# The experts' chosen tokens laid over 128 partitions, four a row, in a one-core image kernel

**Profiler page.** The page is one execution under the profiler, slowest core; times in us unless marked ns, Lnnn a source line. Parts: engine busy times, 40 slices in busy tenths (PEclk is TensorE's granted clock), DMA queues, the critical chain, the costliest instruction groups (busy, mean ns, idle before and its releaser), DMA issues. The chain is left out here.

```text
span 2944.8 us, 76038 instructions
## 1 busy us (share of the span) xinstructions
PE 2745.0 (93%) x17607; PEld 2309.1 (78%) x17607; DVE 2501.7 (85%) x7434; ACT 1955.3 (66%) x4347; POOL 1611.2 (55%) x3823
## 2 busy tenths in 40 slices
PE   6999999999999579999999899999999999999945
PEld 4777777777777479999999888888888888888813
DVE  5999999999999457777777699999999999999943
ACT  4999999999999445555555446666666666666630
POOL 4777777777777200000000068777777777777851
PEclk9999999999999789999999999999999999999957
DMA  4999999999999989999999599999999999999937
GB/s 121 276 317 314 318 324 314 315 314 316 315 318 323 276 340 359 371 361 364 357 354 356 223 328 274 274 266 271 271 269 271 266 270 272 270 270 270 294 132 263
DMA packets 916816, 867.04 MB, mean 294 GB/s; under 512 B 26055, under 2 KB 814029, under 8 KB 904461
## 3 DMA queue, kind: packets, MB, share of 16 engines
q1 hardware_dynamic: 865036, 790.22, 85.9%
q10 hardware_dynamic: 51200, 75.51, 6.8%
q0 software_dynamic: 512, 0.53, 0.1%
HBM read 487.99 MB, written 377.75 MB: 294 GB/s over the span
## 5 line engine op out<-in xcount | busy, mean ns | idle before, releaser
L458 DVE SCALAR_TENSOR_TENSOR stage<-ps_w,mask_T,gates 128x256 f32 (+1 forms) x1152 | 501.9, 479 | 71.0 <-ACT gates L565 56.0
L667 DVE TENSOR_TENSOR lo<-raw,hi 128x1152 fp32r<-128x1152 f32 x256 | 336.2, 1355 | 203.3 <-ACT hi L635 131.9
L526 PE MATMUL ps_w<-w_hi,xT_hi 128*128 128x512 f32 x1152 | 506.3, 440 | 0.4 <-DVE xT_lo L445 0.4
L635 ACT ACTIVATE hi<-raw 128x1152 fp32r (+1 forms) x256 | 304.8, 1241 | 283.8 <-PE ps_p L703 233.6
L527 PE MATMUL ps_w<-w_lo,xT_hi 128*128 128x512 f32 x1152 | 455.5, 395 | 0.0
L528 PE MATMUL ps_w<-w_hi,xT_lo 128*128 128x512 f32 x1152 | 455.3, 395 | 0.0
L565 ACT ACTIVATE gates<-ps_w 128x256 f32<-128x256 f32 x1152 | 403.4, 382 | 75.6 <-PE ps_w L528 57.0
L699 PE MATMUL ps_p<-hi 128*128 128x384 f32 x1152 | 392.5, 341 | 63.4 <-DVE lo L667 59.8
L852 POOL TENSOR_TENSOR x<-branch,x 128x384 f32<-128x384 f32 x384 | 376.9, 1003 | 130.8 <-DVE branch L1072 109.9
L997 ACT ACTIVATE gates<-ps_g 128x384 f32<-128x384 f32 x384 | 189.0, 492 | 349.0 <-PE ps_g L937 347.7
L550 ACT ACTIVATE xn<-xin,small 128x128 f32<-128x128 f32 x960 | 409.1, 490 | 9.9 <-POOL small L493 9.9
(11 more groups left out here) (196 smaller groups left out, 5841.8 us busy)
## 6 DMA issues: line engine op xcount, KB each, us to landing
sides_scratch<-stage SPq DMA_DIRECT2D x144, 1024.0 KB, 7.4
raw<-sides_scratch SPq DMA_DIRECT2D x96, 1536.0 KB, 8.4
xin<-in_x_dram SPq DMA_DIRECT2D x192, 384.0 KB, 5.1
normal_scratch<-xn SPq DMA_DIRECT2D x192, 384.0 KB, 6.8
product_scratch<-prod ACTq DMA_DIRECT2D x128, 576.0 KB, 8.4
prodT<-product_scratch SPq DMA_DIRECT2D x192, 384.0 KB, 4.0
xn<-normal_scratch SPq DMA_DIRECT2D x192, 384.0 KB, 3.5
x<-in_x_dram SPq DMA_DIRECT2D x192, 384.0 KB, 4.7
```

Of the source, the lines that this page charges most:

```text
L458: dve.scalar_tensor_tensor(stage[:, bass.ds(buf, 1), t, :, :, ii // 2, :, ii % 2].rearrange("p b s g c -> p (b s g) c"), ps_w[tile][:, 0:2 ...
L526: pe.matmul(dst[:], hi[:, at], w_hi[:], start=True, stop=False)
```

**Timings so far.**

| what | before |
|---|---|
| time, median of 3 runs | 2940.11 us (2937.95 to 2941.96) |
| profiled execution, its own time | 2946.54 us |
| its span in the trace | 2944.8 us |
| mean granted TensorE clock | 0.971 |
| PE / DVE / ACT / POOL busy | 2745.0 / 2501.7 / 1955.3 / 1611.2 us |
| instructions | 76038 |
| first transfer of the experts' stage issued | 2844.73 us |

**Computes.**

```python
def _L0_ffn_ref(x, gate_w, gate_b, weight1, weight2):     # x: layer-normalised tokens
    B, S, D, E, H, O, K = (512, 2048, 128, 64, 512, 128, 8)
    logits = jnp.einsum('bsd,ed->bse', x, gate_w) + gate_b
    probs = jax.nn.softmax(logits, axis=1)                # over the tokens
    vals, idx = jax.lax.top_k(probs.transpose(0, 2, 1), K)
    topv = vals.transpose(0, 2, 1)
    flat_idx = idx.transpose(0, 2, 1).reshape(Bn, K * E)
    gathered = jnp.take_along_axis(x, flat_idx[:, :, None], axis=1).reshape(Bn, K, E, Dn)
    pooled = jnp.einsum('bked,bke->bed', gathered, topv)
    h = jnp.concatenate([pooled.transpose(1, 0, 2), ones], axis=-1)
    h = jax.nn.gelu(jnp.einsum('ebd,edh->ebh', h, weight1), approximate=False)
    h = jnp.concatenate([h, ones], axis=-1)
    out = jnp.einsum('ebh,eho->ebo', h, weight2).transpose(1, 0, 2)
    weighted = jnp.einsum('beo,bke->bkeo', out, topv).reshape(Bn, K * E, O)
    outputs = jnp.zeros((Bn, Sn, O), dtype=x.dtype)
    return outputs.at[jnp.arange(Bn)[:, None], flat_idx].add(weighted)

t = t + _L0_ffn_ref(_ln_t(t), ...)
```

**Change tried.** The experts' candidate lists are loaded twice, into rows 0 to 63 (by SyncE, as before) and into rows 64 to 127 (by ScalarE's queue). Row e and row 64 + e belong to the same expert: the first takes its token places 0 to 3, the second 4 to 7. Each search, gather, record operation, comparison and scatter then has 128 rows and there are four of them instead of eight. The weighted sums of the two rows are added by the product that also turns them (`fold`), and the expert outputs are laid out twice (`spot`). `ones`, `lower`, `diag` and `idx_bc` grow to 128 x 128 per place.

```diff
+    KH = K // 2
...
-        place = sb("place", [E, NC2])
-        v8 = sb("v8", [E, K])
-        p8 = sb("p8", [E, K], U32)
...
+        place = sb("place", [P, NC2])
+        v8 = sb("v8", [P, K])
+        p8 = sb("p8", [P, K], U32)
+        v8h = sb("v8h", [P, KH])
+        p8h = sb("p8h", [P, KH], U32)
+        fold = sb("fold", [P, E])
+        junk = sb("junk4", [P, NC2])
+        p8f = sb("p8f", [P, KH])
...
+        xg = sb("xg", [P, KH, C])
+        xgn = sb("xgn", [P, KH, C])
...
-        sel = [old[:].rearrange("e h g k -> e (h g k)")[:, 0:K * E].rearrange("e (k a) -> e k a", k=K)
+        spot = sb("spot", [P, 2, E])
+        out_e = sb("out_e", [P, O])
+        diag = place[:, 0:KH * P].rearrange("e (k a) -> e k a", k=KH)
+        idx_bc = sb("idx_bc", [P, KH, P])
+        ones = sb("ones4", [P, P])
+        lower = sb("lower", [P, P])
+        sel = [old[:].rearrange("e h g k -> e (h g k)")[:, 0:KH * P].rearrange("e (k a) -> e k a", k=KH)
...
-        ps_r = [pb(f"ps4_r{n}", [E, 4 * C]) for n in range(2)]
...
+        ps_i = pb("ps4_i", [P, KH * P])
+        ps_r = pb("ps4_r", [P, KH * C])
...
-                sp.dma_start(mv[:, h], cand_v[h * E:(h + 1) * E]).then_inc(values_in, 16)
+                sp.dma_start(mv[0:E, h], cand_v[h * E:(h + 1) * E]).then_inc(values_in, 16)
...
-            for k in range(K):
-                pool.wait_ge(idx_s_done, k // (K // 2) + 1)
+            for k in range(KH):
+                pool.wait_ge(idx_s_done, k // (KH // 2) + 1)
                 pool.indirect_dma_start(out=xg[:, k, :], out_offset=None, in_=out_tokens,
                                         in_offset=bass.IndirectOffsetOnAxis(ap=idx_u[:, k:k + 1], axis=0)
...
-            for k in range(K):
+            for k in range(KH):
                 pool.indirect_dma_start(out=out_tokens,
                                         out_offset=bass.IndirectOffsetOnAxis(ap=idx_su[:, k:k + 1], axis=0),
                                         in_=xgn[:, k, :], in_offset=None,
                                         bounds_check=TOKENS - 1, oob_is_err=False).then_inc(scattered, 16)
-            pool.wait_ge(scattered, 16 * K)
+            pool.wait_ge(scattered, 16 * KH)
...
+            dve.tensor_tensor(fold[:], ident[:, 0:E], ident[:, E:P], ALU.add).then_inc(folded, 1)
+            dve.wait_ge(values_in, 16 * 4)
             mvf = mv[:].rearrange("e h g k -> e (h g k)")
             mif = mi[:].rearrange("e h g k -> e (h g k)")
             link(dve.max(v8[:], mvf))
             link(dve.max_index(p8[:], v8[:], mvf))
+            for u in range(2):
+                rows, some = slice(u * E, (u + 1) * E), slice(u * KH, (u + 1) * KH)
+                dve.tensor_copy(v8h[rows, :], v8[rows, some])
+                last = dve.tensor_copy(p8h[rows, :], p8[rows, some])
+            link(last)
...
-            dve.tensor_scalar(group8[:], p8[:], 3, None, ALU.logical_shift_right)
-            link(dve.tensor_copy(p8f[:], p8[:]))
+            dve.tensor_scalar(group8[:], p8h[:], 3, None, ALU.logical_shift_right)
+            link(dve.tensor_copy(p8f[:], p8h[:]))
...
-            for half_k in range(0, K, K // 2):
-                some = slice(half_k, half_k + K // 2)
-                for k in range(half_k, half_k + K // 2):
-                    last = dve.scalar_tensor_tensor(junk, place[:], p8f[:, k:k + 1], mif, ALU.is_equal, ALU.mult,
+            dve.wait_ge(merged, 16 * 8)
+            for half_k in range(0, KH, KH // 2):
+                some = slice(half_k, half_k + KH // 2)
+                for k in range(half_k, half_k + KH // 2):
+                    last = dve.scalar_tensor_tensor(junk[:], place[:], p8f[:, k:k + 1], mif, ALU.is_equal, ALU.mult,
...
-            for k in range(K):
-                last = dve.tensor_scalar(diag[:, k, :], ident[0:E, 0:E], idx[:, k:k + 1], None, ALU.mult)
+            for k in range(KH):
+                last = dve.tensor_scalar(diag[:, k, :], ident[:], idx[:, k:k + 1], None, ALU.mult)
...
-            dve.wait_ge(gathered, 16 * K)
-            for k in range(K):
+            dve.wait_ge(gathered, 16 * KH)
+            for k in range(KH):
                 last = dve.bn_stats(st[:, k, :], xg[:, k, :])
...
-            for n in range(2):
-                last = dve.tensor_tensor(xgn[:, 4 * n:4 * n + 4, :], ps_r[n][:].rearrange("e (k c) -> e k c", k=4),
-                                         xg[:, 4 * n:4 * n + 4, :], ALU.add)
-            last.then_inc(final_s, 1)
+            dve.tensor_tensor(xgn[:], ps_r[:].rearrange("e (k c) -> e k c", k=KH), xg[:], ALU.add).then_inc(final_s, 1)
...
+            for h in range(2):
+                act.dma_start(mv[E:P, h], cand_v[h * E:(h + 1) * E]).then_inc(values_in, 16)
+            for h in range(2):
+                act.dma_start(mi[E:P, h], cand_i[h * E:(h + 1) * E]).then_inc(merged, 16)
+            for h in range(2):
+                act.dma_start(ms[E:P, h], exp_sum[h * E:(h + 1) * E]).then_inc(merged, 16)
...
-            pe.matmul(ps_i[:], ones[:], place[:, 0:K * E], start=True, stop=True).then_inc(ibc_s, 1)
+            pe.matmul(ps_i[:], ones[:], place[:, 0:KH * P], start=True, stop=True).then_inc(ibc_s, 1)
...
-            pe.transpose(ps_p[:], pooled[:], ident[0:E, 0:E]).then_inc(pT_s, 1)
+            pe.wait_ge(folded, 1)
+            pe.matmul(ps_p[:], pooled[:], fold[:], start=True, stop=True).then_inc(pT_s, 1)
...
-            pe.matmul(ps_oe[:], spot[:], out_w[:], start=True, stop=True).then_inc(order_s, 1)
+            pe.matmul(ps_oe[:], spot[:].rearrange("p u e -> p (u e)"), out_w[:], start=True, stop=True).then_inc(order_s, 1)
...
-            for k in range(K):
-                last = pe.matmul(ps_r[k // 4][:, k % 4 * C:(k % 4 + 1) * C], sel[(K - 1) % 2][:, k, :], out_e[:],
+            for k in range(KH):
+                last = pe.matmul(ps_r[:, k * C:(k + 1) * C], sel[(KH - 1) % 2][:, k, :], out_e[:],
                                  start=True, stop=True)
...
```

More of the change, by code:

```diff
@@ L1128, in experts @@
         spread = sb("spread", [P, HC, E * SW])
-        mv = sb("mv", [E, 2, NG, K])
-        mi = sb("mi", [E, 2, NG, K])
-        ms = sb("ms", [E, 2, NG])
-        place = sb("place", [E, NC2])
-        v8 = sb("v8", [E, K])
-        p8 = sb("p8", [E, K], U32)
[L1136 to L1157, removed]
+        mv = sb("mv", [P, 2, NG, K])
+        mi = sb("mi", [P, 2, NG, K])
+        ms = sb("ms", [P, 2, NG])
+        place = sb("place", [P, NC2])
[6 more added lines that the diff above has]
+        p8f = sb("p8f", [P, KH])
+        group8 = sb("group8", [P, KH], U32)
+        first = sb("first", [P, KH])
+        found = sb("found", [P, KH])
+        later = sb("later", [P, KH])
+        idx = sb("idx", [P, KH])
+        idx_u = sb("idx_u", [P, KH], U32)
+        negm = sb("negm", [P, 1])
+        eg = sb("eg", [P, 2 * NG])
+        zsum = sb("zsum", [P, 1])
+        zrec = sb("zrec", [P, 1])
+        topv = sb("topv", [P, KH])
+        xg = sb("xg", [P, KH, C])
+        xgn = sb("xgn", [P, KH, C])
+        st = sb("st4", [P, KH, 6])
+        mean_var = sb("mean_var", [P, KH, 2])
+        half = sb("half4", [P, KH])
+        var_e = sb("var_e", [P, KH])
+        rstd = sb("rstd", [P, KH])
+        nbias = sb("nbias", [P, KH])
+        pooled = sb("pooled", [P, C])
         b1 = sb("b1", [P, H])
@@ L1161, in experts @@
         out_w = b2
[L1162 to L1167, removed]
-        sel = [old[:].rearrange("e h g k -> e (h g k)")[:, 0:K * E].rearrange("e (k a) -> e k a", k=K)
+        spot = sb("spot", [P, 2, E])
[5 more added lines that the diff above has]
+        sel = [old[:].rearrange("e h g k -> e (h g k)")[:, 0:KH * P].rearrange("e (k a) -> e k a", k=KH)
                for old in (mv, mi)]
         sel_t = diag
-        dup = sb("dup", [E, K])
-        idx_s = sb("idx_s", [E, K])
-        idx_su = sb("idx_su", [E, K], U32)
+        dup = sb("dup", [P, KH])
+        idx_s = sb("idx_s", [P, KH])
+        idx_su = sb("idx_su", [P, KH], U32)
         ps_p = pb("ps4_p", [C, E])
@@ L1177, in experts @@
         ps_ow = pb("ps4_ow", [P, O])
-        ps_oe = pb("ps4_oe", [E, O])
-        ps_i = pb("ps4_i", [E, K * E])
-        ps_r = [pb(f"ps4_r{n}", [E, 4 * C]) for n in range(2)]
+        ps_oe = pb("ps4_oe", [P, O])
+        ps_i = pb("ps4_i", [P, KH * P])
+        ps_r = pb("ps4_r", [P, KH * C])
         w1_in = [sem(f"w1_in{n}") for n in range(GR // 2)]
@@ L1184, in experts @@
         v = sem("p4_v")
+        folded = sem("p4_folded")
         pool_s = sem("p4_pool")
@@ L1222, in _ @@
             for h in range(2):
-                sp.dma_start(mv[:, h], cand_v[h * E:(h + 1) * E]).then_inc(values_in, 16)
+                sp.dma_start(mv[0:E, h], cand_v[h * E:(h + 1) * E]).then_inc(values_in, 16)
             for h in range(2):
-                sp.dma_start(mi[:, h], cand_i[h * E:(h + 1) * E]).then_inc(merged, 16)
+                sp.dma_start(mi[0:E, h], cand_i[h * E:(h + 1) * E]).then_inc(merged, 16)
             for h in range(2):
```

(31 more changed lines are left out.)

**Effect.** Change in run time: -0.32%.

The changed kernel takes 2933.26 us (median of 10 runs, 2930.74 to 2935.86), the kernel before 2941.54 us beside it (2937.95 to 2949.01); the ratio is 0.9968, 95% interval [0.9958, 0.9979]. Timed a second time it was 2936.62 us (12 runs) against 2942.85 us, ratio 0.9982 [0.9971, 0.9992]. By the two ratios it is faster by 5 and 9 us; their intervals together allow 2 to 12 us.

The account below looks back on a forecast made before the run. The experts were taken as bound first by the stream of expert weights; 3.4 (layer two) + 1.0 (record products) + 0.6 (final addition) + 4.4 (scatters) = 9.4 us, so 2940.1 becomes 2930.7 us, range 2926 to 2937.

Parts of the forecast that it names:

- the front would be absorbed by the weight stream: Before expert layer one: it begins 8 to 10 us earlier, but nearly all of that is absorbed by the expert weights' transfers.
- The gap in the stream: Where the third group of second-layer weights waits for layer one: a gap of 1.3 us in the transfers closes.
- the stream starts before the searches: Start of the experts' stage: the weight transfers start before the searches and keep their size.
- the catching up of TensorE: End of layer two: TensorE is level with the weights, with 64 products of 2.7 us left instead of 120 of 5.13.
- a half clock in the tail: TensorE's last products: waiting at every group, it runs them at half clock; part of the case ending at about 2943 us.
- the way to a slower kernel: Experts' end: scatter time grows with rows, TensorE's tail runs at half clock; about 2943 us, chance of slower 0.03.
- The final addition: Behind layer two: one addition instead of two of 1.28 us, saving 0.6 us.
- the record products: Behind layer two: 8 instead of 16 products of 1.96 us, saving 1.0 us.
- The scatters: Kernel's end: four of 128 rows instead of eight of 64, each allowed 0.1 us more, saving 4.4 us.
- The rival, cost in proportion to rows: Kernel's end: scatters of 128 rows start over 2.4 us apart; the milder form gives about 2935 us; no chance of its own.
- layer two's end: Experts' second layer: it ends at 2923.4 instead of 2926.8, saving 3.4 us.

**Why the total was right and one of its terms was not.**

The main cause of the gain is work behind layer two that is paid by the instruction. Four scatters of 128 rows instead of eight of 64 shorten the time from the first scatter's start to the last's from 8.6 to 3.9 us; with only the scatters split again the stage was 5.0 us longer (97.0 against 92.0 us). Record products and final addition give 1.4 us more, the earlier end of layer two 1.6 us, and the time behind the last scatter's start 0.5 us. Measured were 8.3 us between the medians (2941.54 to 2933.26 us) and 8.1 us within the stage; a second timing of the same kernel gave 6.2 us. A gain of more than 0.2%, to which the forecast gave a chance of 0.75, is what the first timing shows (0.32%); the second shows 0.18%. The forecast time of 2930.7 us was 2.6 us too low, 1.4 us of it because the kernel before had its median at 2941.5 us and not at the 2940.1 us of its first three runs.

**That the front would be absorbed by the weight stream was right in the main.** The forecast was that the first expert layer starts 8 to 10 us earlier and nearly none of it reaches the end. It started 9.9 us earlier, and layer two ended 1.6 us earlier. With the second-layer weights halved, and the same products, the change ended layer two 10.5 us earlier and was worth 17.0 us in the stage instead of 8.1. Conversely a front 7.1 us longer than the changed kernel's (searches and gathers done for 64 rows at a time) left the stage at 91.4 and 91.8 us against 92.0 and 91.9; there the last weights landed 0.5 and 0.8 us later, and a higher clock in the last products hid it. The absorption has a bound that the forecast did not name: with the whole front done for 64 rows at a time, 13.0 us longer, the stream ran dry, layer two ended 3.3 us later and the stage took 95.5 us.

**The gap in the stream was right.** The forecast read a gap of 1.3 us, where the third group of second-layer weights waits for layer one, and let it close. It closed: in the kernel before the rate fell to 288 GB/s there (2885 to 2890 us), and it stays at 387 in the changed kernel. In fine windows the full rate ends at 76.7 us from the stage's start before and at 75.3 after, 1.4 us earlier. The landing itself moved by 1.6 us. The last group of weights in the kernel before,

```profile
L1238 SPq DMA_DIRECT2D w_b<-in_L_ffn_weight_dram x2: 5231/5262/5293, 2898.5 to 2903.8; - x2
...
DMA to landing us min/median/max: 19.8/19.8/19.8
```

and in the changed kernel:

```profile
L1243 SPq DMA_DIRECT2D w_b<-in_L_ffn_weight_dram x2: 5284/5363/5442, 2893.7 to 2899.0; - x2
...
DMA to landing us min/median/max: 20.2/20.2/20.2
```

The last of them is issued at 2903.8 and lands 19.8 us later, at 2923.6, or 78.9 us from the stage's start; in the changed kernel it lands at 2899.0 + 20.2 = 2919.2, or 77.2. One premise of the forecast, that the stream starts before the searches, was misread: its first weights are issued at 2852.37 us, and VectorE searches from 2847.62 us on. Nothing hangs on it, since no weight transfer of that part waits for a search.

**The step that failed is the catching up of TensorE.** The forecast took the stream's end at 2922.0 us and TensorE's at 2926.8, 4.8 us behind it, and let TensorE be "level with the stream and have only the last group of 64 left, 2.7 us at that pace". That is 2.1 us won by catching up, which with the gap made 3.4 us; 1.6 was measured, so the term was too large by 1.8 us. All of the 1.6 us is the earlier landing. From the last landing to the end of layer two it is 3.3 us before (2923.6 to 2926.92) and 3.4 us after (2919.2 to 2922.59): the catching up gave nothing. The windows of the kernel before show what was missed:

```profile
2921.00:2922.50 1.50, 0.78 (x29) 0.78 (x33) 0.00 (x0) 0.00 (x0) 0.00 (x0) 1.00 0.57 213
2922.50:2925.50 3.00, 3.00 (x66) 2.68 (x59) 0.00 (x0) 0.00 (x0) 0.00 (x0) 0.50 0.06 20
```

Two things were read wrongly. First, the end of the transfers' rate was taken for the landing. The windows of the changed kernel:

```profile
2916.50:2917.00 0.50, 0.00 (x0) 0.00 (x0) 0.00 (x0) 0.00 (x0) 0.00 (x0) 1.00 1.01 377
2917.00:2917.50 0.50, 0.00 (x0) 0.00 (x0) 0.00 (x0) 0.00 (x0) 0.00 (x0) 1.00 0.57 209
2917.50:2918.00 0.50, 0.00 (x0) 0.00 (x0) 0.00 (x0) 0.00 (x0) 0.00 (x0) 1.00 0.39 147
2918.00:2918.50 0.50, 0.00 (x0) 0.00 (x0) 0.00 (x0) 0.00 (x0) 0.00 (x0) 1.00 0.30 115
2918.50:2919.00 0.50, 0.00 (x0) 0.00 (x0) 0.00 (x0) 0.00 (x0) 0.00 (x0) 0.59 0.08 29
...
2918.60:2918.70 0.10, 0.00 (x0) 0.00 (x0) 0.00 (x0) 0.00 (x0) 0.00 (x0) 0.50 0.12 41
2918.70:2918.80 0.10, 0.00 (x0) 0.00 (x0) 0.00 (x0) 0.00 (x0) 0.00 (x0) 0.50 0.01 0
```

The full rate ends near 2917.3, but the last weights land at 2919.2 and the product that waits for them starts at 2919.26, nearly 2 us later. The Trainium skill, "DMA: Bandwidth & Descriptors", section "Anatomy of one DMA — SWDGE (gpsimd) path", puts most of a transfer's fixed cost of about 2.0 us into the receipt of the last write. That is said of transfers issued by GpSimd; for these, from SyncE's queue, the trace shows only some 0.5 us between the last movement (near 2918.7) and the landing, and in the rest of the 2 us data still move at a falling rate. In the kernel before, too, the full rate ended near 2921.4 and the last weights landed at 2923.6.

Secondly, the 5.13 us for 120 products was taken as one pace, where it is two: the granted clock is 1.00 until 2922.5 and then 0.50 for 3 us. By estimate, with 0.030 us a product at the one (64 in 1.94 us) and 0.051 at the other (64 in 3.25 us), TensorE began its last 64 products near 2924.0, only some 0.4 us behind the landing, and had 2.9 us left. So there was only 0.4 us to catch up, and the changed kernel gave it back: its last 64 products ran at 0.50 nearly throughout and took 3.25 us, where 2.9 had been left before and 2.7 was forecast. The forecast had named a half clock in the tail, but only as part of the way to a slower kernel, and not in its sum. With TensorE kept busy by spare products the last 64 took 1.94 us, and layer two ended 1.3 us sooner at an unchanged landing.

**The final addition was right, the record products a little too large.** The products that add the experts' outputs to the records were to take 1.0 us less, the addition behind them 0.6 us less; measured were 0.8 and 0.6. Eight products on 128 x 128 took 1.16 us, not half of the 1.96 us that sixteen on 64 x 64 took.

**The scatters were right, and were the largest term.** The forecast took 0.1 us more for each scatter of twice the rows and 4.4 us in all (its own figures, 4.9 less four times 0.1, give 4.5); the trace shows 0.07 us more (0.980 against 0.908) and 4.7 us between first and last start. The rival, cost in proportion to rows, would have put the four scatters over 2.4 us apart, so some 7.3 us from the first start to the last; they were 1.3 us apart, and it was 3.9. The Trainium skill, "DMA: Bandwidth & Descriptors", same section, says that many descriptors can be emitted before the incremental cost shows up, and the trace agrees at 64 and 128 rows.

**What was not forecast** is 0.5 us between the last scatter's start and the end (3.9 before, 3.4 after). It is 3.6 to 3.7 us in the kernels with scatters or front split; what it consists of stays open. The forecast total of 9.4 us was near 8.3 in part by luck: 1.8 us too much for layer two's end met 0.8 us too little for the scatters and behind them.

**Open.** In the kernel before, the three waits of layer two (6.0 us) have no named releaser; with half the second-layer weights one of 1.6 us was left, so they go with the traffic, but their mechanism was not tested. Why the clock fell for the last group in the changed kernel and not in the one with searches and gathers split is also open: TensorE had been idle for 3.37 us in the one and 3.49 us in the other. It was hardly chance, since three traces with the shorter front and no spare products show 3.15 to 3.30 us for these 64 products, and all three with a longer one 1.94 us.

**What to carry to other kernels.**

When one resource runs at a constant rate from before a stretch until behind it, price a shorter stretch by when that resource's last gate opens, not by the stretch: here 9.9 us became 1.6, and a front could grow by 7 us with the last landing only 0.5 to 0.8 us later, but with 13 us it was 4.6 us later. The end of the full rate is not that gate: the landing came some 2 us behind it. Behind the last transfer each instruction is paid in full, so that is where fewer instructions with more rows each pay. And compare the traces of a stage from its own start: what lay ahead of this one moved by up to 11 us between executions, more than the effect.

**What the runs showed of the hardware.**

- An indirect scatter from GpSimd took 0.908 us for 64 rows and 0.980 us for 128, 0.30 us apart in both; a gather took 0.900 and 0.952 us. Beside VectorE's searches the first gathers took 1.65 and 1.71 us.
- VectorE's search over 768 candidates took 1.01 us on 64 rows and 1.02 us on 128.
- The products that wait for the last weights started nearly 2 us after the end of the transfers' full rate; the transfer share in between was 0.57, 0.39, 0.30 and 0.08 in half-microseconds, and from the last movement to the landing it was some 0.5 us.
- 64 products of 128 x 128 took 1.94 us at a granted clock of 1.00 and 3.25 us at 0.50 at the same place of the kernel, and which of the two it was differed between kernels that differ only in work some 50 us earlier.
